# Four vector-engine stages that divide attention rows, placed two to three slots apart

### What is the reference?

```python
xn = _layernorm(x)
# attention
scores = einsum('...hqd,...hkd->...hqk', q, k) / sqrt(256)
scores = where(causal, scores, -1e30)
out = einsum('...hqk,...hkd->...qhd', softmax(scores), v).reshape(..., 256) @ w_o
# experts: two of 8 per token, at most 1024 places each
h  = relu(einsum('enc,ech->enh', disp, ew1) + eb1[:, None, :])
eo = einsum('enh,ehc->enc', h, ew2) + eb2[:, None, :]
return x + out + y          # y: eo of a token's two places, weighted
```

### What was edited?

The stages stay in their order; only their slots change. In the loop of VectorE they follow the slot's `reduce`, as before. Since `plan` reads the same slots, it also asks for other amounts of filler: 4.5 of its units (of 256 columns) more for a slot that holds a stage.

```diff
-        ATT0, ATT1 = 20, 4
+        ATT0, ATT1 = (20, 22, 24, 27), (4, 6, 8, 11)
...
-                vec = 0.5 + 2.9 * n1 / 256 + (4.5 if ATT0 <= slot < ATT0 + 4 or (u and ATT1 <= slot < ATT1 + 4) else 0)
+                vec = 0.5 + 2.9 * n1 / 256 + (4.5 if slot in ATT0 or (u and slot in ATT1) else 0)
...
-                    if ATT0 <= slot < ATT0 + 4:
-                        attend(u, g, 0, slot - ATT0)
-                    if u and ATT1 <= slot < ATT1 + 4:
-                        attend(u - 1, (u - 1) % NG, 1, slot - ATT1)
+                    if slot in ATT0:
+                        attend(u, g, 0, ATT0.index(slot))
+                    if u and slot in ATT1:
+                        attend(u - 1, (u - 1) % NG, 1, ATT1.index(slot))
```

### What does the profiler show before the change?

How to read it: one execution, slowest core, us unless ns; L and a number is a source line. 1 busy time by engine, 2 the same in 40 slices (tenths; PEclk the granted TensorE clock), 3 DMA queues, 4 the chain that set the end, 5 groups by cost and what they waited for, 6 DMA issues and landing times.

```text
span 1803.5 us, 35679 instructions
## 1 busy us (share of the span) xinstructions
PE 1720.1 (95%) x12065; PEld 1100.4 (61%) x12065; DVE 1383.7 (77%) x4047; ACT 1157.9 (64%) x2425; POOL 825.0 (46%) x822
## 2 busy tenths in 40 slices
PE   6995999998899999999999999999999999999996
PEld 5874877774455566556555665665565556556654
DVE  6654788766588888888888888888888888888871
ACT  4542545455576777776777677776776677677764
POOL 5652555555433543443444434443533444344443
PEclk9997999998899999999999999999999999999998
DMA  9676555445144555455454545454555445444512
GB/s 323 220 170 200 174 177 167 151 140 142 46 104 68 105 80 103 79 96 95 77 92 75 101 75 101 78 106 77 98 95 96 86 69 101 75 89 78 89 28 36
DMA packets 158598, 196.76 MB, mean 109 GB/s; under 512 B 26619, under 2 KB 133507, under 8 KB 158288
## 3 DMA queue, kind: packets, MB, share of 16 engines
q1 hardware_dynamic: 134192, 172.63, 42.4%
q0 software_dynamic: 24224, 21.85, 8.1%
HBM read 112.80 MB, written 93.91 MB: 115 GB/s over the span
## 4 chain that ended last, share of the span: by engine, by line
PE 82%; DVE 5%; DMA 3%; ACT 3%; issue 3%; SPq 2%; POOL 1%; DVEq 0%; ACTq 0%; POOLq 0%
PE bank L1270 20%; PE bank L1402 15%; PE bank L1423 14%; PE bank L1304 13%; PE bank L1274 6%; PE bank L1275 5%; PE bank L1276 5%; DVE bank L1121 2%; DMA xd<-disp 2%; PE bank L1366 2%; SPq L470 2%; DMA xb<-in_L_attn_x_dram 1%; ACT pt L880 1%; ACT hf L899 1%; PE bank L1283 1%
## 5 line engine op out<-in xcount | busy, mean ns | idle before, releaser
L880 ACT ACTIVATE pt<-bank 128x512 f32<-128x512 f32 (+3 forms) x1536 | 746.0, 493 | 395.1 <-PE bank L1402 367.8
L1121 DVE CUSTOM_DVE_ANT_0 bank<-bank,causal 128x128 f32<-128x128 f32 (+3 forms) x1024 | 502.8, 498 | 180.1 <-PE bank L1304 166.1
L1402 PE MATMUL bank<-qs,ks 98*128 98x512 bf16 (+3 forms) x1536 | 519.3, 338 | 11.2 <-ACT pt L880 6.7
L1304 PE MATMUL bank<-ks,qs 96*128 96x512 bf16 (+3 forms) x1536 | 503.0, 330 | 15.3 <-DVE mxA L1121 6.6
L1124 DVE TENSOR_REDUCE mxB<-bank 128x1 f32<-128x512 f32 x512 | 348.6, 688 | 49.4 <-PE bank L1304 42.6
L1402 PEld LDWEIGHTS bank<-qs,ks 98*128 98x128 bf16 x1536 | 148.6, 97 | 305.8 <-ACT pt L880 217.3
L704 POOL TENSOR_SCALAR_AFFINE_SELECT pt<-pt 128x512 f32<-128x512 f32 x256 | 168.8, 660 | 353.0 <-ACT pt L880 352.7
L1423 PE MATMUL bank<-pt,vh 128*32 128x512 f32 (+3 forms) x3072 | 329.3, 501 | 0.6 <-POOL pt L704 0.6
L726 POOL TENSOR_TENSOR hl<-hf,hh 128x512 fp32r<-128x512 f32 x128 | 163.8, 1279 | 132.3 <-ACT hh L923 132.3
L1304 PEld LDWEIGHTS bank<-ks,qs 96*128 96x128 bf16 x1536 | 150.3, 99 | 50.4 <-DVE mxA L1121 16.9
L1270 PE MATMUL bank<-w2h,hl 128*128 128x256 f32 x512 | 178.4, 348 | 0.0
(11 more groups left out here) (156 smaller groups left out, 3107.5 us busy)
## 6 DMA issues: line engine op xcount, KB each, us to landing
qk_parts<-qst SPq DMA_DIRECT2D x64, 384.0 KB, 2.6
ks<-qk_parts SPq DMA_DIRECT2D x192, 128.0 KB, 4.4
qs<-qk_parts SPq DMA_DIRECT2D x192, 128.0 KB, 7.1
v_ones<-vst SPq DMA_DIRECT2D x64, 256.0 KB
wstage<-in_L_ffn_ew_dram SPq DMA_DIRECT2D x16, 1024.0 KB, 8.5
vh<-v_ones SPq DMA_DIRECT2D x32, 512.0 KB, 3.7
disp<-fill SPq DMA_DIRECT2D x8, 1088.0 KB, 11.9
xd<-disp SPq DMA_DIRECT2D x32, 272.0 KB, 8.6
```

The source lines that it names most:

```text
L880: nc.scalar.activation(pt[s % 2][:, j, 0:nq], bS2[j % 2][:, 0:nq], ACT.Exp, scale=RS).then_inc(exp_done, 1)
L1121: nc.vector.tensor_tensor_reduce(bank, bank, causal[:, 512 - nk:512], 1.0, LOWEST, ALU.add, ALU.max, accum_out=dst).then_inc(s1_max, 1)
L1304: o = mm(bank[:, 0:nk], qs[g][0:KR, qt // 4, j, P * (qt % 4):P * (qt % 4 + 1)], ks[g][0:KR, kc, j, 0:nk], start=True, stop=True)
L1402: o = mm(bank[:, 0:nq], ks[g][0:KR + MROWS, kt // 4, j, P * (kt % 4):P * (kt % 4 + 1)], qs[g][0:KR + MROWS, c, j, q0 - 512 * c:512], start ...
```

### What were the times without the change?

| | before |
|---|---|
| median of 3 runs | 1803.38 us |
| the profiled execution | 1805.22 us, span 1803.5 us |
| granted TensorE clock, mean | 0.984 |
| PE busy | 1720.1 us (95%) |
| DVE busy | 1383.7 us (77%) |
| ACT busy | 1157.9 us (64%) |
| POOL busy | 825.0 us (46%) |
| chain that ended last | PE 82%, DVE 5%, DMA 3%, ACT 3% |

### Did it help?

The kernel now needs 7.1% more time.

The changed kernel takes 1932.65 us (median of 4 runs, 1928.07 to 1934.18) where the kernel before takes 1802.74 us in the same comparison: a ratio of 1.0714, with a 95% interval of 1.0698 to 1.0731. It is 130 us slower; 1801 us was predicted.

A forecast was written before the change was run, and what follows sets the result against it. TensorE was taken to set the pace in the 32 units; 1803.4 - 5 + 3 + 1 = about 1802 us, with perhaps 1 us more from shorter slots, gave 1801 us, range 1787 to 1815 us.

The forecast's parts named there:

- What slots 8 and 24 gain, other slots lose, and to first order TensorE's sum stays: Filler per unit on TensorE: the amount is fixed, so moving it between slots leaves TensorE's sum unchanged to first order.
- The moves of the early rows start about 4 us later and land close to slot 33 ... I add 1 us: Early rows' transfers, needed by ScalarE in slot 33, where it waited 6.7 us in all: 1 us added.
- The multiply that should miss GpSimd's subtraction: VectorE's multiply, shown at 1.45 us beside GpSimd's subtraction, should mostly miss that subtraction in slot 8.
- The 5 us of gain: Slot 10's maxima product about 0.3 us late; if half the units pay this, 16 x 0.3 = about 5 us won.
- The feared overload of VectorE in slots 24 to 27: Four reductions, a multiply and a transpose make 3.9 us; TensorE may wait 0.1 us a unit, 3 us in all.
- The other side named in the forecast, 1816 us,: VectorE limits slots 24 to 31, ScalarE waits, multiply meets GpSimd, 0.4 us in 32 units; slower by over 0.2%: 0.34.

### Why was the prediction wrong?

The main cause of the 130 us: the change shifted two transfers and a group of small copies, none of them in the diff, out of gaps that they had only just fitted. TensorE waited 44.0 us for the experts' next chunk of rows (2.3 before), ScalarE 20.1 us for the divided attention rows (6.7 before), the two copies of token rows on VectorE grew from 12.0 to 49.0 us (their durations added up, though the two overlap), and behind long waits TensorE ran at its lower clock. With the chunk's load put ahead in SyncE's queue the changed kernel took 1864.7 us instead of 1932.7; with the parts of the attention rows also made nine slots later, 1830.8 us. The same two moves took the kernel before from 1803.0 to 1793.7 us only, so some 93 of these 102 us belong to the change. Of the other 37 us some 34 come with the new filler order, for the most part by a path that the runs do not show.

- **"What slots 8 and 24 gain, other slots lose, and to first order TensorE's sum stays": this step failed.** The amount of filler stays, but its order is fixed, and 7 pieces in slots 8 and 24 bring later parts forward. The chunk's transposes moved from slot 32 to 26 in the fourth unit of each sequence, 2.1 us earlier in one that was followed through the traces, and the copies that follow them fell beside GpSimd in others. With the filler's new order alone, the stages in their old slots, the kernel took 1856.9 us, 55 us more than before.
- **"The moves of the early rows start about 4 us later and land close to slot 33 ... I add 1 us": right place, wrong size.** With the stages' new slots alone the kernel took 1855.4 us, 54 us more than before. ScalarE waited 28.1 us for the attention rows, up to 4.6 us at a time, and TensorE's waits for ScalarE rose to 26.1 us. The second unit of each sequence pays most, as a load of expert weights stands ahead of the transfer. With up to 1.2 us of waiting in such a unit before, "close to slot 33" was a missed deadline, not a small term.
- **What was not seen at all: the chunk's load stands behind the moved transfers.** SyncE's program waits for the last stage before it issues the attention rows, then q and k, then the chunk. The last stage went from slot 7 to slot 11, so in the same fourth unit the load started 19.5 us into the unit and not 16.2. It takes some 8 us and had 0.7 us to spare there. The stages alone made TensorE wait 14.6 us for it, the filler alone 8.6, both together 44.0: the slack counts once when both ends move, and each half alone also moved the other end a little the good way.
- **The multiply that should miss GpSimd's subtraction missed it in part.** All multiplies took 55.7 us before and 35.2 after; 31 of 64 were longer than 0.6 us before and 16 after. The new slots are not the only reason: with the filler's new order alone, the stages in their old slots, they took 37.4 us. It brought next to nothing: with the stages in their new slots, the old filler, and both transfers in time, the kernel took 1796.3 us; the kernel before with the same two transfers in time took 1793.7. The 5 us of gain were a term without a payer, since TensorE was rarely late for that reason.
- **The feared overload of VectorE in slots 24 to 27 was at most a small part.** With the old filler, the first units of a sequence are as long as before (0.0 us in sum) with all stages in their new slots. With the new filler order and both transfers in time there is 1.0 us of waiting in each fourth unit: the chunk's transposes end in slot 26 there, so VectorE works on them in slot 27 together with the last stage.
- **The other side named in the forecast, 1816 us,** had ScalarE's wait and another meeting of the multiply with GpSimd in it. Both exist, but neither is the larger part. With the stages in their new slots, the old filler and both transfers in time, the multiply does meet GpSimd in slot 24 of the fourth units (1.2 us), and TensorE waits 0.4 us; but that is seven units and not 32. What grew most beside GpSimd were the copies, and the chunk and the clock were in no term. In one fourth unit a wait of 5.2 us was followed by 7.8 us at a granted clock of 0.58, which is worth another 3.3 us by estimate.

What stays open: with both transfers in time the new filler order still costs some 34 us (1830.8 against 1796.3 us): 9.8 us in the first units of a sequence, 9.2 in the fourth, 8.5 in the third, the rest in the second and at the end. The waits of TensorE that show there are for VectorE's late maxima, 16.9 us in all against 3.1 with the old order. Those of the fourth units are told above; the others, about 0.6 us in each first and in four of the third units, were not isolated, and the larger part of the 34 us shows in no such wait.

### What carries over to other kernels?

When work moves to a later slot, follow what it releases: which queue waits for it in order, what stands behind it in that queue, and by when each of those is read. When a planner reads the same constants, list what it moves as well, and where. Where a trace shows a load without a wait, work out its slack (issue, duration, first use) before calling it safe: here 0.7 us in one unit of 40 us, and none in three others.

### What did the runs show of the hardware?

Two copies of 128 x 2 elements took 3.26 and 2.67 us where they average 0.17 us in the kernel before with both transfers in time: they sat through three GpSimd instructions in a row, an indirect DMA, a mask and a subtraction, and ended with the last. The multiply of two tiles showed the same on a smaller scale, 1.45 us when it began behind a subtraction and 0.42 us when it began 0.25 us ahead of one. With the stages in their new slots, the old filler and both transfers in time, each of the 22 multiplies over 0.6 us had a GpSimd instruction begin before it, and ended 0.28 us after that one. The Trainium skill, "SBUF — State Buffer", section "Who interferes with whom", says that VectorE shares a port pair with GpSimd that is held for a whole instruction, and that copies in two-port modes, and `tensor_tensor` with both inputs in SBUF against a GpSimd operation that reads SBUF, contend for it. These traces agree; in them a small copy outwaits three GpSimd instructions, not one.

The cost of a wait was not its length: in the fourth units of the sequences, 33.9 us of TensorE's waits for the chunk went when its load was put ahead, and 44.2 us came back. In one of these units the granted clock behind the wait was 0.58 for 7.8 us; without the wait the whole unit ran at 1.00.
